# A two-layer gated cross-attention kernel: one copy and several waits and steps reordered on four engines

### What is the reference?

```python
x = x + tanh(g_xattn[0]) * L0_xattn(layernorm(x), ctx, mask, position_bias, ...)
x = x + tanh(g_ffn[0])   * L0_ffn(layernorm(x), qweight, lut4, lut8, bias)
x = x + tanh(g_xattn[1]) * L1_xattn(layernorm(x), ctx, Wq, Wk, Wv, Wo, q_norm_w, k_norm_w)
x = x + tanh(g_ffn[1])   * L1_ffn(layernorm(x), weight, bias)

def L1_xattn(latents, context, Wq, Wk, Wv, Wo, ...):    # 32 heads, 8 key/value heads
    kv = concatenate([context, latents], axis=1)
    q, k, v = latents @ Wq, kv @ Wk, kv @ Wv
    q, k = rms_norm(q), rms_norm(k)
    probs = softmax(q @ k.T / sqrt(128))
    return (probs @ v) @ Wo
```

### What does the change do?

- GpSimd: the root of layer 1's last pair of rows ahead of the last low part of the first weights.
- ScalarE: in the first group of projections the copy `part2(0, 2)` ahead of the rounding of the value weights. In layer 1's second slot the rounding of queries and keys ahead of the exponentials; in the last slot the probabilities ahead of the row block of the last feed-forward.
- VectorE: in the second slot the inverse sums behind the low parts of queries and keys, and one weight rounding moved there from the first slot; in the last slot the probabilities' low parts first.
- TensorE: the first feed-forward waits for its weight's low parts chunk by chunk. In the second slot the next queries ahead of the transposed probabilities. In the last slot the transposed rows behind the transposed probabilities, and the first feed-forward block behind scores and attention output.

```diff
--- before.py
+++ after.py
@@ -735,8 +735,8 @@
 
             k_root(1)
             q_root(1, 0)
+            row_roots(2, 3)
             first_low(4)
-            row_roots(2, 3)
 
             def slot1(t, j, tail=False):
                 i = BODY * t + j
@@ -913,10 +913,10 @@
                     quarter12(s, 1)
                     part2(s, 2)
                 else:
+                    part2(s, 2)
                     act.wait_ge(vsum_done, 4)
                     act.wait_ge(product_done, 8)
                     nc.scalar.activation(vw_hi[:, S2:S4 + 1, :, :], vraw[:, S2:S4 + 1, :, :], ACT.Copy).then_inc(vw_hi_done, 1)
-                    part2(s, 2)
                 part4(s, 2)
                 part1(s, 3)
                 quarter12(s, 2)
@@ -1224,12 +1224,14 @@
                 first = isinstance(t, int) and t == 0
                 last = isinstance(t, int) and t == TL - 1
 
-                if not (first and j == 0):
+                if not (first and j <= 1):
                     exponentials1(i, (j - 1) % 2)
                 act.wait_ge(qt1_ps, i + 1)
                 nc.scalar.activation(qt_hi[:, :], Q1B[:, :], ACT.Copy).then_inc(qt1_hi_done, 1)
                 act.wait_ge(kt1_ps, i + 1)
                 nc.scalar.activation(kt_hi[:, :], KVB[:, 0:256], ACT.Copy, scale=kw[:, 0:1]).then_inc(kt1_hi_done, 1)
+                if first and j == 1:
+                    exponentials1(i, (j - 1) % 2)
                 if first and j == 1:
                     transposed_hi(2, 6)
                     transposed_hi(2, 7)
@@ -1239,10 +1241,10 @@
                 if first and j == 0:
                     normed_rows(2, 6)
                     normed_rows(2, 7)
+                if not (first and j == 0):
+                    probabilities_hi(i)
                 if last and j == BODY - 1:
                     transposed_hi(3, 0)
-                if not (first and j == 0):
-                    probabilities_hi(i)
                 if not (last and j == BODY - 1):
                     q_out(i + 2)
                 if first and j == 0:
@@ -1939,7 +1941,7 @@
                 last = isinstance(t, int) and t == TL - 1
                 lag1 = not (first and j < 1)
                 ahead = not (last and j == BODY - 1)
-                if lag1:
+                if lag1 and not (first and j == 1):
                     inverse_sums1(i)
                 dve.wait_ge(qt1_hi_done, i + 1)
                 nc.vector.tensor_tensor(qt_lo[:, :], Q1B[:, :], qt_hi[:, :].bitcast(fp32), ALU.subtract).then_inc(qt1_lo_done, 1)
@@ -1947,13 +1949,16 @@
                 nc.vector.scalar_tensor_tensor(out=kt_lo[:, :], in0=KVB[:, 0:256], scalar=kw[:, 0:1],
                                                in1=kt_hi[:, :].bitcast(fp32), op0=ALU.mult,
                                                op1=ALU.subtract).then_inc(kt1_lo_done, 1)
+                if first and j == 1:
+                    inverse_sums1(i)
+                    split_hi(1, 0, 1)
                 if not last and 1 <= j < 6:
                     split_lo(t + 1, j - 1, (t + 1) % 2)
                 if not (first and j < 2):
                     accumulate1(i - 1, (j - 2) % B)
                 if last and j == BODY - 1:
+                    probabilities_lo(i)
                     transposed_lo(3, 0)
-                    probabilities_lo(i)
                 if last and j in (3, 5, 7):
 
                     dve.wait_ge(acc1_done, i - 1)
@@ -1986,7 +1991,6 @@
                 if first and j == 0:
                     transposed_lo(2, 4)
                     transposed_lo(2, 5)
-                    split_hi(1, 0, 1)
                 if lag1:
                     output1_lo(i)
             for j in range(BODY):
@@ -2383,6 +2387,8 @@
                     pe.wait_ge(facc_done, count - (3 if phase_no == 1 else 2))
                 n = len(terms)
                 for k, (x_part, w_part, c) in enumerate(terms):
+                    if phase_no == 1 and b == 0 and k % 3 == 0:
+                        pe.wait_ge(fw_lo_done, c + 1)
                     op = nc.tensor.matmul(bank[FFN_BANK[phase_no][b]][:, :], x_part[:, c, tok(b)], w_part[:, c, :],
                                           start=(k == 0), stop=(k == n - 1))
                 op.then_inc(fy_ps, 1)
@@ -2409,7 +2415,6 @@
             transpose_weight(3)
             transpose_rows(1, 2)
             transpose_rows(1, 3)
-            pe.wait_ge(fw_lo_done, C)
             low_ffn(0)
             low_ffn(1)
             transpose_rows(1, 4)
@@ -2524,20 +2529,17 @@
                 if first and j < 2:
                     transpose_rows(2, 4 + 2 * j)
                     transpose_rows(2, 5 + 2 * j)
+                if first and j == 1:
+                    queries(2, own, i + 2)
+                    pe.wait_ge(xt_lo_done, 3 * B - 2)
+                if not (first and j < 1):
+                    transposed_probabilities1(i)
+                if ahead and not (first and j == 1):
+                    queries((j + 1) % B, other if j == BODY - 1 else own, i + 2)
                 if last and j == BODY - 1:
 
                     pe.wait_ge(kt1_lo_done, U)
                     transpose_rows(3, 0)
-                if not (first and j < 1):
-                    if first and j == 1:
-                        pe.wait_ge(xt_lo_done, 3 * B - 2)
-                    transposed_probabilities1(i)
-                if ahead:
-                    queries((j + 1) % B, other if j == BODY - 1 else own, i + 2)
-                if last and j == BODY - 1:
-                    pe.wait_ge(fw_hi_done, 2 * C)
-                    pe.wait_ge(qt1_lo_done, U)
-                    last_ffn(0)
                 if first and j == 0:
                     pe.wait_ge(facc_done, B)
                 pe.wait_ge(qt1_lo_done, i + 1)
@@ -2552,6 +2554,9 @@
                         pe.wait_ge(xt_lo_done, 3 * B)
                     attention_output1(i, (j - 1) % 4)
                 if last and j == BODY - 1:
+                    pe.wait_ge(fw_hi_done, 2 * C)
+                    pe.wait_ge(qt1_lo_done, U)
+                    last_ffn(0)
                     transpose_rows(3, 1)
 
             for j in range(BODY):
```

### What does the profiler show before the change?

The page is one execution under the profiler, slowest core; times in us unless marked ns, Lnnn a source line. Parts: engine busy times, 40 slices in busy tenths (PEclk is TensorE's granted clock), DMA queues, the critical chain, the costliest instruction groups (busy, mean ns, idle before and its releaser), DMA issues.

```text
span 1697.1 us, 30970 instructions
## 1 busy us (share of the span) xinstructions
PE 1669.0 (98%) x10269; PEld 1480.3 (87%) x10269; DVE 1190.9 (70%) x2245; ACT 1000.8 (59%) x2540; POOL 600.7 (35%) x584
## 2 busy tenths in 40 slices
PE   8999999999999999999999999999999999999998
PEld 7999999999888888888887788888888888888886
DVE  6444446576787787777878877767676767677676
ACT  5344434345767667677676665666656665666563
POOL 2322223210434444434434533333333333333343
PEclk9999999999999999999999999999999999999999
DMA  6444444544333333333322010201020111111001
GB/s 229 169 148 173 148 148 148 190 164 147 106 103 100 109 116 96 121 99 112 113 94 106 26 60 26 63 20 52 25 62 22 49 37 49 34 37 40 14 7 50
DMA packets 80591, 153.31 MB, mean 90 GB/s; under 512 B 6544, under 2 KB 58128, under 8 KB 76944
## 3 DMA queue, kind: packets, MB, share of 16 engines
q1 hardware_dynamic: 80528, 152.50, 26.7%
HBM read 108.43 MB, written 44.04 MB: 90 GB/s over the span
## 4 chain that ended last, share of the span: by engine, by line
PE 84%; DVE 9%; ACT 4%; issue 3%; DMA 1%; POOL 1%; DVEq 0%; SPq 0%; ACTq 0%; POOLq 0%
PE bank L2091 21%; PE bank L2038 15%; PE bank L2040 14%; PE bank L2039 14%; PE bank L2268 6%; PE bank L2487 3%; PE bank L2304 2%; PE bank L2226 2%; PE bank L2386 2%; PE bank L2513 2%; DVE wl L1538 1%; PE bank L2214 1%; DVE sc L1546 1%; DVE residual L1553 1%; DVE residual L1555 1%
## 5 line engine op out<-in xcount | busy, mean ns | idle before, releaser
L2038 PE MATMUL bank<-w_hi,xt_hi 128*128 (+2 forms) x512 | 178.0, 348 | 0.8 <-DVE qt_lo L1945 0.8
L748 POOL TENSOR_TENSOR p<-p,rn 128x512 f32<-128x512 f32 x128 | 133.1, 1041 | 122.3 <-DVE rn L1917 119.1
L2040 PE MATMUL bank<-w_hi,xt_lo 128*128 (+2 forms) x512 | 172.6, 337 | 0.0
L2039 PE MATMUL bank<-w_lo,xt_hi 128*128 (+2 forms) x512 | 171.3, 335 | 0.0
L691 POOL TENSOR_TENSOR pr<-pr,rn 128x512 f32<-128x512 f32 x64 | 67.5, 1055 | 291.4 <-DVE rn L1563 291.4
L1204 ACT ACTIVATE p<-bank,nb,q_r 128x256 f32<-128x256 f32 x256 | 141.0, 561 | 4.7 <-DVE nb L1912 2.1
L610 POOL TENSOR_TENSOR q_r<-q_ms,half 128x4 f32<-128x4 f32 x64 | 64.4, 1007 | 192.2 <-DVE q_ms L1891 192.2
L1049 ACT ACTIVATE pr<-sc,nmax 128x128 f32<-128x128 f32 x256 | 99.9, 391 | 39.9 <-DVE nmax L1548 39.5
L2038 PE MATMUL bank<-w0o_hi,ot_hi 128*128 128x512 f32 x256 | 105.4, 412 | 5.0 <-DVE residual L1555 4.5
L610 POOL TENSOR_TENSOR k_r<-k_ms,half 128x2 f32<-128x2 f32 x64 | 56.8, 888 | 147.8 <-DVE k_ms L1870 147.8
L2038 PE MATMUL bank<-w_hi,ot_hi 128*128 (+1 forms) x256 | 106.1, 414 | 1.9 <-DVE ot_lo L1933 1.9
(11 more groups left out here) (293 smaller groups left out, 5605.5 us busy)
## 6 DMA issues: line engine op xcount, KB each, us to landing
stage<-w SPq DMA_DIRECT2D x35, 512.0 KB, 3.3
keys_of_layer<-kout SPq DMA_DIRECT2D x16, 1024.0 KB, 4.5
values_of_layer<-vout SPq DMA_DIRECT2D x16, 1024.0 KB, 5.2
kt<-keys_of_layer SPq DMA_DIRECT2D x64, 256.0 KB, 3.4
vs<-values_of_layer SPq DMA_DIRECT2D x64, 256.0 KB, 2.8
vraw<-wv SPq DMA_DIRECT2D x10, 1024.0 KB, 6.7
kraw<-wk SPq DMA_DIRECT2D x16, 512.0 KB, 5.4
stage0o<-w SPq DMA_DIRECT2D x16, 512.0 KB, 3.3
```

The lines of the kernel that those rows point to most:

```text
L748: pool.tensor_tensor(p1[:, half_p:half_p + 2, :], p1[:, half_p:half_p + 2, :], rn1[:, half_p:half_p + 2].unsqueeze(2).to_broadcast([P, 2, ...
L2038: nc.tensor.matmul(out_ap, l_hi, r_hi, start=(c == 0), stop=False)
L2039: nc.tensor.matmul(out_ap, l_hi, r_lo, start=False, stop=False)
L2040: op = nc.tensor.matmul(out_ap, l_lo, r_hi, start=False, stop=(c == n - 1))
```

### How fast was the old version?

| what | value |
|---|---|
| time, median of 3 runs | 1698.21 us (1696.67 to 1699.2) |
| profiled execution | 1699.0 us, span 1697.1 us |
| mean granted TensorE clock | 0.999 |
| TensorE busy (PE) | 1669.0 us, 98% |
| VectorE busy (DVE) | 1190.9 us, 70% |
| ScalarE busy (ACT) | 1000.8 us, 59% |
| GpSimd busy (POOL) | 600.7 us, 35% |
| HBM traffic | 90 GB/s over the span |

### Did it help?

The kernel needs nearly the same time, 0.32% less.

The changed kernel takes 1694.44 us (median, 1691.47 to 1695.68, 11 runs) against 1699.3 us (1696.67 to 1701.06, 11 runs). The ratio is 0.9968 with a 95% interval of 0.9959 to 0.9977: 4.9 us faster, where 7.3 us were forecast; 1694.44 us lies inside the stated range of 1688 to 1695.5. The kernel before was measured again later, with lower medians of 1698.49 us (23 runs) and 1698.24 us (11 runs), so the gain may be nearer 4.3 us. The profiled execution is of 1691.6 us, with a span of 1689.8 us against 1697.1, which is 7.3 us less. So one execution fits the sum, and the median doesn't. That is luck in the choice of the execution: its mean clock is 1.000, where that of 7 of the 11 is 0.999, and it lacks a wait of 1.3 us that the next profile has.

A forecast was written before the change was run, and what follows sets the result against it. TensorE, busy in 98% of the span, was taken as the bound, so only its waits could pay: 4.6 + 1.4 + 0 + 1.3 = 7.3 us, so 1691 us, range 1688 to 1695.5.

The forecast's parts named there:

- the sum: Whole kernel: first copy 4.6, feed-forward 1.4, layer 1's second slot 0, last slot 1.3, together 7.3 us saved.
- The copy ahead of the rounding: First projections: key copy moved ahead ends near 34.5, before TensorE wants it at 35.04, removing 3.05 us idle.
- the first slots' transfers: Opposite case: early TensorE runs into them, losing all 3.05 us; with other losses about 1702 us; slower given 0.02.
- No idle time, no fall of the clock: After the first copy's wait: without the idle time, no clock fall to 0.53 until about 42.4; estimated 1.6 us more.
- The feed-forward by chunk: Feed-forward: TensorE's 1.61 us wait for four roundings shrinks, as later roundings keep ahead of the matmuls; 1.4 us.
- Layer 1's second slot: Queries partly fill the 2.25 us probabilities wait, but low parts still come near 966.5, so TensorE waits there; 0 us.
- The last slot: Layer 1's last slot: waits of 0.53, 0.63 and 0.97 us shrink to about 0.8 together; 1.3 us.

The follow-up runs named there:

- the next profile: Profile from timing the changed kernel again with no edit: 1694.16 us (11 runs), ratio to the kernel before 0.9973; the profiled execution took 1694.41 us.

### Why the gain came, and why it was smaller than forecast

**The main cause.** The kernel is faster because TensorE, busy 98% of the time, no longer waits 3.05 us for a key copy, 1.61 us for the feed-forward's four weight roundings, and about 1.7 us less in layer 1's last slot. The time of 1694.4 us lies inside the range that was forecast, 1688 to 1695.5 us, but one term of its sum did not come. The median is 4.9 us lower (1694.4 to 1699.3 us), and not 7.3, for two reasons. The fall of TensorE's clock that was to vanish with the first wait still comes in most executions, behind another wait of about 2.5 us in layer 1's second slot (seen there in the one profile of this kernel that caught a fall, and gone in 6 of 6 executions once that wait was filled): 14 of 22 executions of the changed kernel have a mean clock below 1.000, with a median of 1694.6 us against 1692.7 us for the other eight. And TensorE, now ahead, meets a copy that is late by 1.3 us in the next group of projections.

**The copy ahead of the rounding: right, and partly given back.** The forecast put the copy's end at 34.5 us, before TensorE's need, and it ended at 34.67. In the profile after, this part gained 4.6 us up to the feed-forward, exactly the forecast. In four of the six profiles with this edit and the other groups unchanged TensorE then waits 1.25 to 1.37 us near 54 us. A second copy stands on ScalarE behind a second rounding, and that one behind a sum of GpSimd, as the first did. The forecast named the first slots' transfers as what could take the gain back, but had no term for it in the sum. In the two profiles without this wait the transfer ahead of the sums lands 0.9 us or more earlier (44.0 and 44.1 us, against 45.0 to 45.7), and the last sum starts before VectorE's low part and takes 1.30 us; in the others it starts behind the low part and takes 2.42 us. With the copies put first in every group the wait was gone, and the kernel took 1692.0 us.

**No idle time, no fall of the clock: right at the spot, wrong for the kernel.** This is the step that failed. The forecast booked 1.6 us as saved, since the fall of the clock behind the first wait, near 39 to 42 us, would not come. There it did not: the granted clock is 1.00 from 39 to 43 us in every profile with this edit. But the forecast read one trace as if each execution had its one fall there. The kernel before has executions without one (8 of the 34 whose clock is on record, near 1697 us) and, by the time lost, with several (three of 34 at 0.997, 1701 to 1702 us). What counts is how many falls an execution has, and the change left a second wait of the same kind. Executions at full clock went from 1696.9 to 1692.7 us and those below it from 1698.5 to 1694.6 us, some 4 us either way, and 26 of 34 had a fall before and 14 of 22 after: most of the 1.6 us never came. With that wait filled with 15 transposes that compute nothing used, all six executions had the full clock and the median was 1692.7 us. They ran on another chip than 11 of the 22, and there the kernel before had its fall in 9 of 11. With the first copy moved alone, the fall followed the 2.24 us wait for the probabilities that the kernel before has at the same place, and the kernel gained only 1.8 us.

The Trainium skill, TensorE: Matmul & The Clock Gate, Part 1, says that "the default state is throttled, and activity releases the throttle", which agrees with these runs: activity without purpose kept the clock up in 6 of 6. Of the change to full speed at the start it says that its point varies run to run; the falls here vary too, as one and the same kernel had them in 14 of 22 executions.

**The feed-forward by chunk: right.** Forecast 1.4 us; the wait of 1.61 us is gone and the first matmul starts 1.7 us earlier against the row transposes ahead of it. With the second slot's old order put back, the stretch from those transposes to layer 1's last slot is 1.4 us shorter than before the change (749.83 to 748.39 us).

**Layer 1's second slot: forecast 0, measured a loss of 0.4 us.** The forecast said that the queries would fill the wait for the probabilities and that VectorE would make TensorE wait for their low parts instead. That is what happened: 2.25 us before the transposes became 2.54 us before the attention output. With the old order put back alone, the stretch was 0.4 us shorter (748.82 to 748.39 us). The forecast had VectorE deliver the low parts as early as before, nearly without a gap. In the trace VectorE's queue got slower: it idles 0.93 us for ScalarE's sums, and its low part of a weight, which has the same place in its order, now falls beside GpSimd's scaling of the probabilities and takes 1.95 us, against 1.22 us before. The timeline of the kernel after:

```profile
954.69 0.17 DVE L1919 RECIPROCAL rn<-sum 128x2 f32<-128x2 f32 x1 [0.93 <-ACT p L1204]
...
953.84 2.50 POOL L748 TENSOR_TENSOR p<-p,rn 128x512 f32<-128x512 f32 x2 [2.84 <-DVE rn L1919]
...
955.48 1.95 DVE L1867 TENSOR_TENSOR w_lo<-stage,w_hi 128x1024 fp32r<-128x1024 f32 x1
```

Moved behind the attention output, where GpSimd is idle, the same low part took 1.22 us again, and that stretch of the kernel was 0.8 us shorter:

```profile
964.75 1.22 DVE L1867 TENSOR_TENSOR w_lo<-stage,w_hi 128x1024 fp32r<-128x1024 f32 x1
```

The Trainium skill, SBUF — State Buffer, Who interferes with whom, has this: "A DVE instruction with two SBUF inputs contends with a GpSimd instruction that reads SBUF". VectorE's row agrees: both inputs of this subtraction lie in SBUF, and it takes 0.73 us longer while it overlaps the scaling by 0.86 us. GpSimd's row says nothing of it, as its two scalings took 2.50 us with the subtraction moved away too. That this contention and nothing else makes the 0.73 us, and how much of the 0.4 us it makes, was not tried by itself.

**The last slot: right, a little better.** Forecast 1.3 us, measured 1.7 us: 38.8 to 37.1 us from the output projection laid into the last slot to the end, in every profile with this edit. The three waits of 0.53, 0.63 and 0.97 us became one of 0.34, or of 0.15 and 0.30.

**The sum again**, by the profile of the changed kernel in its usual course: 3.3 us up to the feed-forward (4.6 less 1.3), 1.0 between, 1.7 at the end, less 1.5 for the fall behind the second slot's wait, makes 4.5 us (1697.1 to 1692.6). The 1.0 is the feed-forward's 1.4 less the second slot's 0.4.

### What carries over to other kernels?

Count the falls of the clock over many executions and not in one trace: a wait that brings one is only worth its clock if no other wait of that length stays in the list. When a wait is taken from the bounding engine, look one round later for the same pattern, here a copy that frees a bank behind a rounding that waits for a third engine, since its slack was there only while the engine came late. Work brought forward into a wait helps only if the operand behind the wait comes earlier too.

### What did the hardware show that was not expected?

- Idle times of 2.24 and 2.51 us were followed by a granted clock of 0.50 (1.2 GHz) in two profiled executions, while 2.19 to 2.56 us at the same place were followed by 1.00 (2.4 GHz) in four others. A fall seen in a trace cost 1.5 us (750.33 to 748.82 us from the row transposes ahead of the feed-forward to layer 1's last slot).
- Filling a wait with useless transposes (1.86 us of them, 0.66 us left idle) made the kernel no faster at full clock, and steadier: 1690.99 to 1693.43 us over 6 runs, against 1691.36 to 1695.85 us over 11 of the changed kernel on another chip.
- One GpSimd sum of 128x512 took 1.30 us in one execution and 2.42 us in another of the same kernel, both beside a low part of VectorE. It took 1.30 us where it started first (48.01 against 48.50 us), and 2.42 us where the low part did (48.59 against 49.10 us).
